# Values for pairs of heads computed ahead of the shares, and one bank that sums the share products of all heads

**Trace summary.** The page is one execution under the profiler, slowest core; times in us unless marked ns, Lnnn a source line. Parts: engine busy times, 40 slices in busy tenths (PEclk is TensorE's granted clock), DMA queues, the critical chain, the costliest instruction groups (busy, mean ns, idle before and its releaser), DMA issues.

```text
span 1451.1 us, 20133 instructions
## 1 busy us (share of the span) xinstructions
PE 1369.7 (94%) x6566; PEld 1096.4 (76%) x6566; DVE 1236.8 (85%) x1816; ACT 1005.3 (69%) x1603; POOL 629.8 (43%) x684
## 2 busy tenths in 40 slices
PE   5899889898998999999699999999999999999998
PEld 4688767676776877777468888888888888888886
DVE  5677867868888787888579999999999999999998
ACT  5666555565755766766457777777777777777776
POOL 0333334553444534324315554554455455544550
PEclk9899989999999999999789999999999999999999
DMA  5200000000000000000023223332332233223231
GB/s 174 84 1 1 1 0 1 1 8 11 22 1 8 2 1 1 1 1 1 1 92 133 109 108 126 127 108 108 130 123 108 108 134 119 108 109 138 115 137 58
DMA packets 22715, 95.16 MB, mean 66 GB/s; under 512 B 3008, under 2 KB 4544, under 8 KB 14272
## 3 DMA queue, kind: packets, MB, share of 16 engines
q1 hardware_dynamic: 22656, 94.42, 17.8%
HBM read 92.83 MB, written 1.57 MB: 65 GB/s over the span
## 4 chain that ended last, share of the span: by engine, by line
PE 79%; DVE 12%; ACT 5%; issue 2%; POOL 1%; DMA 0%; DVEq 0%; ACTq 0%
PE banks L177 21%; PE banks L178 21%; PE banks L179 21%; PE banks L1390 5%; DVE arena_f L882 3%; PE banks L1372 3%; PE banks L1368 2%; PE banks L1375 2%; DVE small L1021 2%; ACT arena_f L621 2%; DVE arena_f32r L1028 1%; ACT arena_f32r L630 1%; PE banks L1218 1%; PE banks L1225 1%; DVE arena_f32r L1011 1%
## 5 line engine op out<-in xcount | busy, mean ns | idle before, releaser
L1100 DVE TENSOR_TENSOR arena_f<-arena_f 128x1024 f32<-128x1024 f32 x256 | 351.9, 1375 | 29.4 <-DMA arena_f<-comb 13.8
L1096 DVE TENSOR_TENSOR arena_f32r<-arena_f,arena_f32r 128x1024 fp32r<-128x1024 f32 x256 | 345.9, 1351 | 15.2 <-ACT arena_f32r L671 14.2
L177 PE MATMUL banks<-arena_f32r 128*128 128x512 f32 (+3 forms) x848 | 347.8, 410 | 5.3 <-DVE arena_f32r L1068 4.2
L695 ACT ACTIVATE arena_f<-banks,arena_f 128x1024 f32<-128x1024 f32 x252 | 281.8, 1118 | 82.1 <-PE banks L179 82.1
L179 PE MATMUL banks<-arena_f32r 128*128 128x512 f32 (+3 forms) x848 | 328.7, 388 | 0.0
L178 PE MATMUL banks<-arena_f32r 128*128 128x512 f32 (+3 forms) x848 | 328.7, 388 | 0.0
L671 ACT ACTIVATE arena_f32r<-arena_f 128x1024 fp32r<-128x1024 f32 x256 | 272.8, 1066 | 77.6 <-PE banks L179 75.8
L416 POOL TENSOR_TENSOR arena_f32r<-arena_f,constants 128x256 fp32r<-128x256 f32 x128 | 169.3, 1322 | 349.0 <-DMA arena_f<-in_ew 303.3
L401 POOL TENSOR_TENSOR arena_f<-arena_f,small 128x512 f32<-128x512 f32 (+2 forms) x192 | 181.4, 959 | 304.8 <-DVE small L1034 304.8
L621 ACT ACTIVATE arena_f<-banks,small 128x512 f32<-128x512 f32 (+3 forms) x256 | 155.4, 607 | 144.2 <-DVE small L1021 140.2
L177 PE MATMUL banks<-normed_hi,arena_f32r 128*128 128x512 f32 x596 | 244.8, 411 | 6.0 <-ACT arena_f L676 6.0
(11 more groups left out here) (181 smaller groups left out, 1667.9 us busy)
## 6 DMA issues: line engine op xcount, KB each, us to landing
arena_f<-comb SPq DMA_DIRECT2D x63, 1024.0 KB, 4.8
arena_f<-in_ew SPq DMA_DIRECT2D x64, 257.0 KB, 2.7
arena_f<-in_ffn SPq DMA_DIRECT2D x1, 4630.5 KB, 14.1
arena_f<-in_a SPq DMA_DIRECT2D x1, 2048.0 KB, 11.0
arena_f<-in_tok SPq DMA_DIRECT2D x1, 1024.0 KB, 5.1
arena_f<-in_a SPq DMA_DIRECT2D x4, 256.0 KB, 7.6
out<-residual SPq DMA_DIRECT2D x2, 512.0 KB, 2.6
comb<-arena_f SPq DMA_DIRECT2D x1, 512.0 KB, 4.3
```

Source lines behind the costliest of these rows:

```text
L177: pe.matmul(o, w_hi, x_hi, start=start, stop=False, **kw)
L695: g = A(HG[k % 4], bank(4 + 2 * (k % 2), 2), ACT.Gelu, bias=WRAW[i][:, 512 + k // 2:513 + k // 2])
L1096: V.tensor_tensor(HLO[k % 2], HG[k % 4], HHI[k % 2].bitcast(F32), ALU.subtract).then_inc(s["hl"], 1)
L1100: V.tensor_tensor(HG[k % 4], HG[k % 4], CB[i][:, 1024 * (k % 2):1024 * (k % 2) + 1024], ALU.mult)\
```

**Old kernel.**

| what | value |
|---|---|
| time, median of 3 | 1449.93 us (1449.64 to 1452.02) |
| profiled execution: time, span | 1452.95 us, 1451.1 us |
| busy TensorE, VectorE, ScalarE, GpSimd, share of the span | 94%, 85%, 69%, 43% |
| 280 to 560 us: busy TensorE, VectorE, ScalarE | 257.71, 224.25, 173.51 us of 280 |
| 680 to 750 us: busy TensorE, VectorE, ScalarE, granted clock | 55.38, 42.70, 34.85 us of 70, 0.78 |
| 750 to 1430 us: busy TensorE, VectorE | 680.00, 646.28 us of 680 |

**Reference program.**

```python
q, kk, v = (einsum('bsd,hed->bhse', x, W) for W in (Wq, Wk, Wv))
dot = where(causal, einsum('bhse,bhte->bhst', q * scale, kk * scale), -inf)
weights = softmax(dot, axis=-1)
heads_out = einsum('bhst,bhte->bhse', weights, v)
return heads_out.transpose(0, 2, 1, 3).reshape(b, s, H * K) @ Wu.T
```

**Change tried.** The tokens are no longer transposed. Instead, tokens times Wv-Wu (`values`) is computed for two heads at once, 256 columns, half of a pair's tokens at each step, evicted to `UHI` and `ULO`, and used as the weights of `mix`. All heads of a sequence add into one bank, 6 or 7 in turn, which the residual takes directly; `project` and the eviction of a head's output are gone. The value products use bank 0 in turn with the query. The residual addition and all side work stand one step earlier, the loop is one step shorter, and on VectorE the maxima `top(2)` and `top(3)` stand ahead of the side work at places a and b.

```diff
+        UHI = [ra(0, 1024), ra(15360, 1024)]
+        ULO = [ra(1024, 1024), ra(16384, 1024)]
...
+        def value_half(n):
+            return 1 - n % 2 if layer(n) == 0 else n % 2
+        def y_bank(b):
+            return bank(6 + b % 2)
...
-            return H * (b + 1) + 2
+            return H * (b + 1) + 1
...
 # ScalarE
+            def values(n):
+                p, z = n // 2, value_half(n)
+                act.wait_ge(s["u_mm"], n + 1)
+                if p >= 2:
+                    act.wait_ge(s["av"], 8 * p - 8)
+                A(UHI[p % 2][:, 512 * z:512 * (z + 1)], bank(0), ACT.Copy).then_inc(s["u_hi"], 1)
...
                 beside(n, "b")
-                if third:
-                    p = n - 2
-                    act.wait_ge(s["av"], 4 * p + 4)
-                    A(OHI[p % 2], bank(6), ACT.Copy).then_inc(s["o_hi"], 1)
                 if first:
+                    values(n)
                     exps(3)
...
 # VectorE
-                if n % H == 3 and n > H:
+                if n % H == 2 and n > H:
                     b = batch(n) - 1
-                    dve.wait_ge(s["y_mm"], b + 1)
+                    dve.wait_ge(s["av"], 4 * H * (b + 1))
...
-                    V.tensor_tensor(bchunk(HT, b % B), bank(7), bchunk(HT, b % B), ALU.add).then_inc(s["y_add"], 1)
+                    V.tensor_tensor(bchunk(HT, b % B), y_bank(b), bchunk(HT, b % B), ALU.add).then_inc(s["y_add"], 1)
...
-                beside(n, "a")
                 if first:
                     top(2)
+                beside(n, "a")
                 if second:
                     part(n - 1, 2)
                 if first:
                     over(2, 3)
+                    top(3)
                 beside(n, "b")
                 if first:
-                    top(3)
-                if third:
-                    p = n - 2
-                    dve.wait_ge(s["o_hi"], p + 1)
-                    V.tensor_tensor(OLO[p % 2], bank(6), OHI[p % 2].bitcast(F32), ALU.subtract).then_inc(s["o_lo"], 1)
-                if first:
+                    values(n)
                     over(3, 4)
...
 # TensorE
-                if n:
+                if n == 1:
                     pe.wait_ge(s["q_lo"], n)
+                if n > 1:
+                    pe.wait_ge(s["u_lo"], n - 1)
...
-                if k == 0:
-                    if m % H == 0:
-                        pe.wait_ge(s["side_read"], until("tokens", batch(m)))
-                    if m:
-                        pe.wait_ge(s["o_lo"], m)
+                p, g, b = m // 2, m % H, batch(m)
+                if m % 2 == 0 and k % 2 == 0:
+                    pe.wait_ge(s["u_lo"], 2 * p + 1 + k // 2)
+                if g == 0 and k == 0 and b >= 2:
+                    pe.wait_ge(s["y_add"], b - 2 + 1)
+                v = slice(256 * j + 128 * (m % 2), 256 * j + 128 * (m % 2) + 128)
                 pe.wait_ge(s["pt_lo"], 4 * m + k + 1)
-                three(pe, bank(6)[:, at:512], x[:, 128 * j:128 * (j + 1)], x[:, 512 + 128 * j:512 + 128 * (j + 1)],
-                      PTHI[k][:, at:512], PTLO[k][:, at:512], k == 0, k == 3, skip_group_check=True)\
-                    .then_inc(s["av"], 1)
+                three(pe, y_bank(b)[:, at:512], UHI[p % 2][:, v], ULO[p % 2][:, v], PTHI[k][:, at:512], PTLO[k][:, at:512],
+                      (g, k) == (0, 0), (g, k) == (H - 1, 3), skip_group_check=True).then_inc(s["av"], 1)
+
+            def values(n):
+                p, z, b = n // 2, value_half(n), chunk(n)
+                g = 2 * (p % (H // 2))
+                if n + 1 < NH:
+                    pe.wait_ge(s["q_lo"], n + 2)
+                w_hi, w_lo = MNH[:, g:g + 2, 2, :], MNH[:, g:g + 2, 3, :]
+                for i in range(2):
+                    at = 512 * b + 128 * (2 * z + i)
+                    o = bank(0)[:, 256 * i:256 * (i + 1)].rearrange("p (h c) -> p h c", h=2)
+                    ins = three(pe, o, XHI[:, at:at + 128], XLO[:, at:at + 128], w_hi, w_lo, True, True)
+                ins.then_inc(s["u_mm"], 1)
...
                 if first:
                     scores(n, 3)
+                    values(n)
                 beside(n, "b")
                 if third:
                     mix(n - 2, 3)
                 if second:
                     turn(n - 1, 3)
-                if fourth:
-                    project(n - 3)
                 beside(n, "c")
```

More of the change, by code:

```diff
@@ L93, in vocabulary_tower @@
         WP = [FA[0:DH1, 4608 + 1024 * i:5632 + 1024 * i].rearrange("p (w c) -> p w c", w=4) for i in range(2)]
-        XTB = [ra(1024 * i, 1024) for i in range(2)]
         MN = ra(4096, 4096)
@@ L100, in vocabulary_tower @@
         PTLO = [ra(at, 512) for at in (13824, 14848, 19200, 20224)]
-        OHI = [ra(15360 + 1024 * i, 512) for i in range(2)]
-        OLO = [ra(15872 + 1024 * i, 512) for i in range(2)]
+        UHI = [ra(0, 1024), ra(15360, 1024)]
+        ULO = [ra(1024, 1024), ra(16384, 1024)]
         NMAX = SM[:, 0:8]
@@ L163, in vocabulary_tower @@
             x_hi0 x_lo0 x_hi1 x_lo1 x_hi3 x_lo3 x_hi4 x_lo4 squares seed newton rstd
-            xtb_hi xtb_lo mn_mm mn_hi mn_lo mn1_hi mn1_lo
-            rden p_pool p_done q_mm q_hi q_lo s_mm nmax exp pt_mm pt_hi pt_lo av o_hi o_lo y_mm y_add
+            mn_mm mn_hi mn_lo mn1_hi mn1_lo
+            rden p_pool p_done q_mm q_hi q_lo s_mm nmax exp pt_mm pt_hi pt_lo av u_mm u_hi u_lo y_add
             side_mm side_read gate_w gate_bc mod w_hi w_lo h1_lo ln_gain off_ln off_out ffn_out
@@ L221, in vocabulary_tower @@
                   "turned": (7, "b"), "first": (7, "c")}
-        HEADS = {0: (30, "b"), 1: (32, "b"), 2: (33, "a"), 3: (34, "c")}
+        HEADS = {0: (28, "a"), 1: (29, "b"), 2: (31, "b"), 3: (33, "b")}
         def start_of(b):
-            return H * (b + 1) + 2
-        PLACES = [((H * bb - 3, "a"), ("tokens", bb)) for bb in range(2 * B)]
-        PLACES += [(HEADS[p], ("heads", p)) for p in HEADS]
+            return H * (b + 1) + 1
+        PLACES = [(HEADS[p], ("heads", p)) for p in HEADS]
         for b_ in range(B):
@@ L420, in split_weights @@
                     .then_inc(s["wsplit2" if w else "wsplit1"], 1)
-            pool.wait_ge(s["y_mm"], 2 * B)
+            pool.wait_ge(s["av"], 4 * NH)
             for e in range(NW):
@@ L495, in first_norm @@
                     A(bchunk(XHI, c), bchunk(XN, c), ACT.Copy).then_inc(s["x_hi0"], 1)
-            def tokens(bb):
-                act.wait_ge(s["side_mm"], until("tokens", bb))
-                A(XTB[bb % 2][:, 0:512], bank(5), ACT.Copy).then_inc(s["xtb_hi"], 1)
             def heads(p):
@@ L566, in beside @@
             def beside(n, at):
-                for bb in range(1, 2 * B):
-                    if (n, at) == (H * bb - 3, "a"):
-                        tokens(bb)
                 for p in HEADS:
@@ L613, in step @@
             def step(n):
-                first, second, third = n < NH, 1 <= n <= NH, 2 <= n <= NH + 1
+                first, second = n < NH, 1 <= n <= NH
                 m = n - 1
@@ L658, in _ @@
             A(SM[:, 146:147], EPS, ACT.Exp)
-            tokens(0)
             query(0)
-            for n in range(NH + 2):
+            for n in range(NH + 1):
                 step(n)
@@ L820, in gains @@
                         .then_inc(s["ln_gain"], 1)
[L822 to L826, removed]
             def heads(p):
@@ L1007, in beside @@
                         share(b)
+            def values(n):
+                p, z = n // 2, value_half(n)
+                half = slice(512 * z, 512 * (z + 1))
+                dve.wait_ge(s["u_hi"], n + 1)
+                V.tensor_tensor(ULO[p % 2][:, half], bank(0), UHI[p % 2][:, half].bitcast(F32), ALU.subtract)\
+                    .then_inc(s["u_lo"], 1)
             def query(n):
@@ L1034, in over, with last_product @@
                     V.reciprocal(RDEN[:, 4 * i + lo:4 * i + hi], DEN[:, 4 * i + lo:4 * i + hi]).then_inc(s["rden"], 1)
+                def last_product():
+                    w = seen(layer(n), ORDER[layer(n)][3])
+                    dve.wait_ge(s["rden"], 3 * n + 3)
+                    V.tensor_scalar(PB[i][:, 3, 0:w], PB[i][:, 3, 0:w], RDEN[:, 4 * i + 3:4 * i + 4], None, ALU.mult)\
+                        .then_inc(s["p_done"], 1)
                 if first:
@@ L1061, in step @@
                     over(2, 3)
+                    top(3)
                 beside(n, "b")
                 if first:
-                    top(3)
-                if third:
-                    p = n - 2
-                    dve.wait_ge(s["o_hi"], p + 1)
-                    V.tensor_tensor(OLO[p % 2], bank(6), OHI[p % 2].bitcast(F32), ALU.subtract).then_inc(s["o_lo"], 1)
-                if first:
+                    values(n)
                     over(3, 4)
[L1071 to L1074, removed]
+                    last_product()
                 beside(n, "c")
             first_norm()
-            tokens(0)
             query(0)
             gains()
```

(25 more changed lines are left out.)

**Forecast.** TensorE, working through 64 heads in program order, was taken to set the pace before the experts' stretch. Savings of 3 + 4 + 2.4 + 1 + 5, about 15 us, gave 1435 us, range 1422 to 1447.

**Outcome.** The kernel now needs 1.4% less time.

The changed kernel took 1430.08 us (median, 1429.69 to 1433.55), the kernel before 1450.97 us beside it: 20.9 us less, a ratio of 0.9858 (95% interval 0.984 to 0.9876). The profiled execution has a span of 1427.8 us and a time of 1429.69 us.

The account below looks back on a forecast made before the run.

Parts of the forecast that it names:

- The order: VectorE takes third and fourth score tiles' maxima ahead of side work; 5 us of the scores' 23.7 us wait for exponentials.
- the other terms: Token transposes 3 us, waits on a head's output split 4 us, the last head's end 2.4 us, first head's start 1 us.
- TensorE's work traded even: Per head on TensorE, three projection products go and six value products come: 0.72 against 0.72 us.
- The token transposes: Eight sets on TensorE, at most 0.60 us each, go with their evictions on ScalarE and VectorE: 3 us taken.
- the waits on the split of a head's output: On TensorE, the product that waited for a head's output to be split no longer does: 4.0 us in two waits.
- the last head's way to the residual: At the end, the last head's output need not be evicted, split and projected: 2.4 us from copy to residual addition.
- The first head about 1 us sooner: At the start of the heads, the first head starts about 1 us sooner.
- The way to the other side: Each head waits 0.2 us on the shared bank's eviction or a fourth exponential; 64 heads lose 13 us; chance slower 0.09.

**Why the prediction was right, and which term was too small.**

The prediction was 1435 us, faster, and the kernel took 1430.08: the side and the range held, and the sum was 15 us where 20.9 were gained. That it came so near is partly luck. The order was given 5 us and brought 13.5; the other terms were given 10.4 us, and with the order already in place they and the side work's earlier step brought 8.3 (1438.38 to 1430.08), without it 5.2 (1451.83 to 1446.64).

The main cause is the order of VectorE's list. With nothing changed in the kernel before but the maxima of the third and fourth score tiles put ahead of the side work, it took 1438.38 us against 1451.83, 13.5 us less. With the third alone it took 1439.29 against 1450.75, 11.5 us less; with the fourth alone 1450.85 against 1450.91. With the whole change but this order it took 1446.64 us, 16.6 us more than with it. What the third maximum ahead does: ScalarE's wait for maxima falls from 114.6 to 94.0 us and VectorE's idle time over 47 steps from 99.1 to 92.4 us. The timeline of one step shows how: ScalarE works on the exponential while VectorE does the side work. These 6.7 us are most of the 10.8 by which the 47 steps became shorter; 1.5 more are side-work products of VectorE that ran faster, and the rest was not separated.

Point by point:

- TensorE's work traded even, 0.72 us against 0.72 per head, three projection products for six value products. Right: most steps without side work take 6.99 us before and 7.01 after. The row that priced the projection was of a share product; the projection's own second and third products take the same, 0.24 and 0.25 us.
- The token transposes, about 3 us. About right: with nothing of the change left but the values and the one bank, the seven steps that had transposes within the loop became 4.2 us shorter in sum (0.28 to 0.80 each), in a profile of one of the shorter executions of that kernel.
- 4.0 us for the waits on the split of a head's output and 2.4 us for the last head's way to the residual. Both lay at the end of the loop, and together they gave 4.44 us, not 6.4: the last head's first maximum to the last residual addition took 24.89 us before and 20.45 after, and 22.65 in the profile with only the values and the one bank. The path was right and the sum of the two terms too large.
- The first head about 1 us sooner: 0.41 us in the two profiles, 49.65 us before and 49.24 after, while the same mark scatters from 47.8 to 50.6 us in the profiles of seven other variants, so it can't be told.
- The order, 5 us of the 23.7 that the scores waited for exponentials, "since VectorE must do that side work later all the same". This is the term that was mis-sized: it measured 13.5 us. The step that failed was to price it from TensorE's waits. Those point at the fourth tile, whose exponential TensorE waited for 18.6 us against 5.1 for the third's, and moving the fourth's maximum alone took 8.8 us off TensorE's wait for exponentials and nothing off the time. The third's alone took only 4.8 us off that wait and 11.5 off the time. The gain came by VectorE's list, 6.7 us of it by idle time that the prediction never counted.
- Side work one step earlier had no term. With it put back one step later the changed kernel took 1432.94 us, 2.9 us more; the two intervals overlap, so it may be nothing.
- The way to the other side, a wait of 0.2 us per head on the bank that value products and queries share, or on a fourth exponential behind the value copy: TensorE waited 1.1 us for that bank in all, and its wait for exponentials is 6.0 us.

The values with their one bank bring 1.6 us without the order and 5.4 us with it. Whether the parts really fail to add stays open, because three of ten executions of the kernel with the values and the one bank alone took about 1444.7 us, 7 us under the kernel before, and seven took 1449 to 1453. VectorE's wait for the exponential by itself isn't the gain either: a run that filled 7.0 us of that wait with side work, by moving the reciprocals back, took 1452.38 us against 1450.91. Its shares came later, other waits of VectorE grew as much, and its idle time over the 47 steps was 100.2 us, no less than the 99.1 before.

**What to carry to other kernels.**

On engines that work in program order, put what another engine is waiting for ahead of work that only its own engine needs; here two lines in another place brought 13.5 us where the whole change brought 20.9, and the restructured products by themselves brought 1.6 us by the median. A long total in one engine's list of waits doesn't say that moving its releaser will pay: look at a single heavy step on all engines, and see which engine is idle while the one that it waits for does something else. Two reorderings that look like one change are worth separate runs.

**What the runs showed of the hardware.**

The same VectorE product of 128x1029 took 1.28 us in one place and up to 2.15 in another. In the step of the 33rd head, in the kernel before, it ran from 339.33 for 2.15 us while GpSimd had this:

```profile
339.35 1.04 POOL L354 TENSOR_TENSOR residual<-residual,small 128x512 f32<-128x512 f32 x1
```

With the third maximum ahead, VectorE's product (from 335.44) took 1.28 us and GpSimd's addition twice its time:

```profile
335.49 2.13 POOL L354 TENSOR_TENSOR residual<-residual,small 128x512 f32<-128x512 f32 x1
```

One of the two pays somewhat less than the other's duration: VectorE 0.87 us beside an addition of 1.04, GpSimd 1.09 beside a product of 1.28. The Trainium skill, page "SBUF — State Buffer", section "SBUF: two separate sides", states that VectorE and GpSimd share a port pair as an exclusive lock and that the loser blocks; these two rows agree. VectorE's start is recorded first in both, by 0.02 and 0.05 us, so they don't show what decides who pays. In this step, 0.95 of the 1.49 us gained come from two of these products, but over the kernel they aren't the main cause: all 32 together took 44.4 us before, 44.8 with both maxima ahead, 42.9 with the third alone and 44.2 after.
